# Reordered loads and tiles at the head of an adaLN layer, and its attention gate as sixteen columns

## The diff under test

- The load of the key weights is issued only once the second block of x has landed; before, it was issued right behind the value weights, ahead of that wait.
- The values of the first two blocks stand in front of the keys of both; the second block's transposes stand behind the fourth value tile. The square roots move with them: that of chunk 4 behind the second value tile, 5 behind the third, 6 and 7 behind the fourth, and 8 to 11 behind the first block's four key tiles.
- All eight half slabs for sa are issued ahead of the first query weights; before, the last three were issued behind them (and behind their wait for all of x's normalisation).
- The gate ga was formed as rows, already spread over 128 partitions, by 16 matmuls of 512 columns a slab with a replicated c. Now it is formed as sixteen columns like the other vectors (64 matmuls of one column a slab), the sign and floor are applied to those columns, and each quarter is spread to rows by four fp32 matmuls of ones with a diagonal. Each slab's tile stands one step earlier than before (steps 11 to 14), at the end of its step.

```diff
--- before.py
+++ after.py
@@ -55,14 +55,10 @@
         tiles = [("q", j + 1, r) for r in range(4)]
         if j in MOD_STEP:
             tiles.append(("m",) + MODS[MOD_STEP.index(j)])
-        if j == 12:
-            tiles.insert(2, ("m", GA_, 0))
-        if j == 13:
-            tiles.insert(1, ("m", GA_, 1))
-        if j == 14:
-            tiles.insert(0, ("m", GA_, 2))
+        if j >= 11:
+            tiles.insert(4 if j < 14 else 3, ("m", GA_, j - 11))
         put(tiles, 16 * j, 16)
-    put([("m", GA_, 3)] + [("wo", t) for t in range(4)], 240, 20)
+    put([("row", s) for s in range(4)] + [("wo", t) for t in range(4)], 240, 20)
     return plan
 
 
...
@@ -71,13 +67,15 @@
 
 
 
-HEAD = [t for b in range(4) for t in [("v", 4 * b + i) for i in range(4)]
-        + [("k", b, kh) for kh in range(4)]]
+HEAD = ([("v", tc) for tc in range(8)]
+        + [("k", b, kh) for b in range(2) for kh in range(4)]
+        + [t for b in (2, 3) for t in [("v", 4 * b + i) for i in range(4)]
+           + [("k", b, kh) for kh in range(4)]])
 SA_BEHIND = {("k", 1, 1): 0, ("k", 1, 3): 1, ("v", 9): 2, ("v", 11): 3,
              ("k", 2, 1): 4, ("k", 2, 3): 5, ("v", 13): 6, ("v", 15): 7}
 
-ROOTS = {("k", 0, 0): (4, 5), ("k", 0, 1): (6, 7), ("v", 5): (8,), ("v", 6): (9,),
-         ("v", 7): (10,), ("k", 1, 0): (11,), ("v", 9): (12,), ("v", 10): (13,),
+ROOTS = {("v", 1): (4,), ("v", 2): (5,), ("v", 3): (6, 7), ("k", 0, 0): (8,),
+         ("k", 0, 1): (9,), ("k", 0, 2): (10,), ("k", 0, 3): (11,), ("v", 9): (12,), ("v", 10): (13,),
          ("v", 11): (14,), ("k", 2, 0): (15,)}
 
 
...
@@ -171,17 +169,17 @@
     negmax = sb("negmax", [128, 2], F32, O_S + 3136)
     esum = sb("esum", [128, 2], F32, O_S + 3168)
     rsum = sb("rsum", [128, 2], F32, O_S + 3200)
-    junk = sb("junk", [128, 2, 128], F32, O_S + 3232)
+    ones = sb("ones", [128, 128], F32, O_S + 3232)
     csilb = sb("csilb", [128, 16], BF16, O_S + 4288)
     sab = sb("sab", [128, 16], BF16, O_S + 4320)
+    gac = sb("gac", [128, 3, 16], F32, O_S + 4352)
     bias = sb("bias", [128, 2, 4], F32, O_S + 4256)
 
 
     O_C = O_S + 4608
-    csib = sb("csib", [128, 16, 128], BF16, O_C)
+    gdi = sb("gdi", [128, 2, 4, 128], F32, O_C)
     wot = sb("wot", [128, 2, 512], F32, O_C)
     gacc = sb("gacc", [128, 512], F32, O_C)
-    ones = sb("ones", [128, 128], F32, O_C + 2048)
 
 
     O_H = O_C + 4096
...
@@ -443,16 +440,14 @@
         for s in range(4):
             load_ca(s)
         load_wb(0, wv, 0)
+        e.wait_ge(d_x[3], 32)
         load_wb(1, wk, 0)
-        e.wait_ge(d_x[3], 32)
-        for i in range(5):
+        for i in range(8):
             load_sa(i)
         e.wait_ge(ln_xh, 16)
         for i in range(2):
             e.dma_start(wq0[i][:, :, :], wq[1024 * i:1024 * (i + 1), 0:512]
                         .rearrange("(c p) n -> p c n", p=128)).then_inc(d_wq0, 16)
-        for i in range(5, 8):
-            load_sa(i)
         e.wait_ge(dt_mm, done("b", 1))
         load_wb(1, wq, 512)
         e.wait_ge(dt_mm, done("b", 0))
...
@@ -476,12 +471,12 @@
         load_mod(*MODS[7])
         e.wait_ge(dt_mm, done("m", *MODS[7]))
         load_wb(1, wq, 1536)
+        e.wait_ge(dt_mm, done("q", 11, 3))
+        load_mod(GA_, 0)
         for s in range(4):
-            if s == 0:
-                e.wait_ge(dt_mm, done("q", 11, 3))
-            else:
-                e.wait_ge(dt_mm, done("m", GA_, s - 1))
-            load_mod(GA_, s)
+            if s < 3:
+                e.wait_ge(dt_mm, done("m", GA_, s))
+                load_mod(GA_, s + 1)
             e.wait_ge(dt_mm, done("q", 12 + s, 3))
             e.dma_start(wos[:, s, :, :], slab(wo, s * 512)).then_inc(d_wo[s], 16)
 
...
@@ -583,19 +578,20 @@
                 s = tile[2]
                 e.wait_ge(d_wa[s], 16)
                 mm = columns(out, wa[s], csilb, 4)
-            elif tile[0] == "m" and tile[1] != GA_:
+            elif tile[0] == "row":
+                q = tile[1]
+                if lo == 0:
+                    e.wait_ge(one_ok, 1)
+                    e.wait_ge(ga_di, q + 1)
+                for kc in range(lo // 4, hi // 4):
+                    mm = e.matmul(out[:, kc * 128:(kc + 1) * 128], ones[:, :],
+                                  gdi[:, q % 2, kc, :], start=(kc == 0),
+                                  stop=(kc == 3), skip_group_check=True)
+            elif tile[0] == "m":
                 slot, count = landed(*tile)
                 if lo == 0:
                     e.wait_ge(d_wb[slot], count)
                 mm = columns(out, wb[:, slot], csilb, 4, lo, hi)
-            elif tile[0] == "m":
-                slot, count = landed(*tile)
-                if lo == 0:
-                    e.wait_ge(c_rep, 1)
-                    e.wait_ge(d_wb[slot], count)
-                for kc in range(lo, hi):
-                    mm = e.matmul(out, csib[:, kc, :], wb[:, slot, kc, :],
-                                  start=(kc == 0), stop=(kc == 15))
             elif tile[0] == "sa":
                 i = tile[1]
                 e.wait_ge(d_sah[i % 2], 16 * (i // 2 + 1))
...
@@ -661,7 +657,10 @@
             dense(tile)
             if tile in SA_BEHIND:
                 dense(("sa", SA_BEHIND[tile]))
-            if tile[0] == "k" and tile[1] < 3 and tile[2] >= 2:
+            if tile == ("v", 3):
+                for L in range(16, 32):
+                    ln1_tile(L)
+            if tile[0] == "k" and 1 <= tile[1] < 3 and tile[2] >= 2:
                 for L in range(8 * tile[2] - 16, 8 * tile[2] - 8):
                     ln1_tile(16 * (tile[1] + 1) + L)
         e.wait_ge(sa_bf, 1)
...
@@ -864,17 +863,11 @@
                             ALU.add).then_inc(dt_fr[t % 2], 1)
 
         def mod_columns(v, s):
-            row = {SA: 0, CA: 1, SB: 2, CB: 3}[v]
-            column_evict(("m", v, s), modc[:, row, 4 * s:4 * s + 4],
+            dst = gac[:, 0, :] if v == GA_ else modc[:, {CA: 1, SB: 2, CB: 3}[v], :]
+            column_evict(("m", v, s), dst[:, 4 * s:4 * s + 4],
                          1.0 if v in (CA, CB) else 0.0)
 
-        def replicate(dst, src, sig):
-
-            for kc in range(16):
-                ins = e.tensor_scalar(dst[:, kc, :], id_bf[:, :], 0.0,
-                                      src[:, kc:kc + 1], ALU.mult, ALU.add)
-            ins.then_inc(sig, 1)
-
+        e.memset(ones[:, :], 1.0).then_inc(one_ok, 1)
         e.wait_ge(c_sil, 1)
         e.wait_ge(d_c, 32)
         e.tensor_scalar(csilb[:, :], csil[:, :], 0.0, None, ALU.add).then_inc(c_bf, 1)
...
@@ -888,7 +881,6 @@
 
         ln1_block(0)
         e.wait_ge(d_k, 16)
-        replicate(csib, csil, c_rep)
         for s in range(4):
             mod_columns(CA, s)
             freed(e, "m", CA, s)
...
@@ -896,15 +888,17 @@
                 ln1_evict(L)
         ln1_block(1)
         for tile in HEAD:
-            if tile[0] == "k" and tile[1] < 3 and tile[2] >= 2:
+            if tile == ("v", 3):
+                for L in range(17, 32, 2):
+                    ln1_evict(L)
+                ln1_block(2)
+            if tile[0] == "k" and 1 <= tile[1] < 3 and tile[2] >= 2:
                 b, kh = tile[1:]
                 for L in range(8 * kh - 15, 8 * kh - 8, 2):
                     ln1_evict(16 * (b + 1) + L)
             if tile in SA_BEHIND:
                 i = SA_BEHIND[tile]
                 column_evict(("sa", i), modc[:, 0, 2 * i:2 * i + 2])
-            if tile == ("k", 0, 3):
-                ln1_block(2)
 
             if tile == ("k", 1, 3):
                 ln1_chunk(12)
...
@@ -942,35 +936,39 @@
             settle()
             return e.scalar_tensor_tensor(dst, sg, 1.0, src, ALU.subtract, ALU.mult)
 
-        def ga_evict(t, s):
+        def ga_gate():
+
+            x, sg, a = (gac[:, i, :] for i in range(3))
+            for s in range(4):
+                freed(e, "m", GA_, s)
+            mark(gate_row(a, x, sg))
+            settle()
+            mark(e.tensor_scalar(a, a, 0.25, None, ALU.max))
+            settle()
+            mark(e.scalar_tensor_tensor(a, sg, 1.0, a, ALU.subtract, ALU.mult))
+            settle()
+
+        def ga_diagonals(q):
+            if q >= 2:
+                e.wait_ge(dt_mm, done("row", q - 2))
+            for kc in range(4):
+                ins = e.tensor_scalar(gdi[:, q % 2, kc, :], id_bf[:, :],
+                                      gac[:, 2, 4 * q + kc:4 * q + kc + 1], None,
+                                      ALU.mult)
+            ins.then_inc(ga_di, 1)
+
+        def ga_evict(q):
+            t = IDX["row", q]
             e.wait_ge(dt_mm, t + 1)
-            dst = ga_b[:, s * 512:(s + 1) * 512]
-            for half in range(2):
-                part = dst[:, 256 * half:256 * (half + 1)]
-                src = bank(6 + t % 2)[:, 256 * half:256 * (half + 1)]
-                sg = junk[:, :, :].rearrange("p a b -> p (a b)")
-                ins = gate_row(part, src, sg)
-                if half == 0:
-                    mark(ins)
```

(36 more changed lines are left out.)

## What the kernel has to compute

```python
mod = (silu(c) @ wmod)                      # 2048 x 12288, six vectors of 2048
sa, ca, ga, sb, cb, gb = mod in six parts
ga = (2 * (ga >= 0) - 1) * max(|ga|, 0.25)  # gb likewise
h  = layernorm(x) * (1 + ca) + sa
x  = x + ga * local_attn(h)                 # 16 heads, 4 key heads, head width 128,
                                            # windows of 512 that see the window before
h  = layernorm(x) * (1 + cb) + sb
x  = x + gb * ffn(h)                        # weights rounded to fp8, width 6144
```

## The kernel as it stood

| | us |
|---|---|
| time, median of 3 runs | 3054.91 (3050.19 to 3407.46) |
| the profiled execution's own time | 3038.95 |
| its span on the slowest core | 3037.4 (cores: 3028.3 to 3037.4) |
| TensorE busy (matmuls) | 2855.7, 94% of the span |
| VectorE / ScalarE busy | 933.8 / 609.9 |
| TensorE busy from 0 to 62 us | 7.15 |
| from 62 to 125 us | 26.75 |
| from 125 to 165 us | 31.93 |
| from 165 to 310 us | 117.15 |
| from 700 to 886 us (end of attention) | 169.61 |
| from 1150 us to the end | 1874.68 of 1887 |

### One profiled run, no edit

One profiled execution on the slowest core, in us unless ns is written; L12 is line 12 of the kernel. 1 busy time (PEld: TensorE's weight loads), 2 busy tenths in 40 slices (PEclk: granted clock), 3 DMA queues, 4 the chain that ended last, 5 costly groups with the idle time before them and its releaser, 6 DMA issues.

```text
span 3037.4 us, 40510 instructions; the slowest of 8 cores (3028.3 to 3037.4 us)
## 1 busy us (share of the span) xinstructions
PE 2855.7 (94%) x15569; PEld 1379.3 (45%) x15808; DVE 933.8 (31%) x1850; ACT 609.9 (20%) x1158; POOL 159.9 (5%) x144
## 2 busy tenths in 40 slices
PE   1588999999899999999999999999999999999999
PEld 1244555555444444444444444444444444444444
DVE  3353878777766301112222011111111111101111
ACT  1121667766423320000000000000000000000000
POOL 1012000000000000000000000000000000000000
PEclk9998999999999999999999999999999999999999
DMA  9987454349436855666967666777365474935763
GB/s 168 194 128 90 62 69 72 57 68 128 112 142 159 147 66 35 49 56 42 82 72 53 93 82 88 92 99 56 28 44 40 30 50 32 63 21 71 94 89 73
DMA packets 259019, 242.91 MB, mean 80 GB/s; under 512 B 6032, under 2 KB 235536, under 8 KB 252432
## 3 DMA queue, kind: packets, MB, share of 16 engines
q0 software_dynamic: 227728, 146.91, 52.8%
q1 hardware_dynamic: 31104, 93.39, 9.9%
HBM read 500.42 MB, written 37.75 MB: 177 GB/s over the span
## 4 chain that ended last, share of the span: by engine, by line
PE 89%; DMA 4%; issue 2%; DVE 2%; another core or an unknown queue 1%; ACT 1%; POOL 0%; DVEq 0%; ACTq 0%; POOLq 0%; SPq 0%
PE PSf L801 22%; PE PSf L758 22%; PE PSf L766 22%; PE PSf L647 7%; PE PSf L638 5%; PE PSf L732 2%; PE PSf L717 2%; PE PSf L613 2%; DMA wa<-wmod 2%; DMA wb<-wmod 1%; PE PSf L695 1%; PE PSf L622 1%; PE PSf L546 1%; ACT s_p L1187 1%
## 5 line engine op out<-in xcount | busy, mean ns | idle before, releaser
L758 PE MATMUL PSf<-h2b,gu 128*128 128x512 bf16 x3011 | 690.0, 379 | 3.2
L766 PE MATMUL PSf<-h2b,gu 128*128 128x512 bf16 x3008 | 689.5, 379 | 3.4
L801 PE MATMUL PSf<-d,fuse 128*128 128x512 fp8e4 x3072 | 663.4, 379 | 2.3 <-DVE fuse L1053 2.3
L1053 DVE SCALAR_TENSOR_TENSOR fuse<-PSf,gsus,sy 128x512 bf16<-128x512 f32 x192 | 144.3, 751 | 1120.9 <-PE PSf L766 1116.6
L801 PEld LDWEIGHTS PSf<-d,fuse 128*128 128x128 bf16 x3072 | 300.4, 98 | 365.2 <-issue 3.3
L766 PEld LDWEIGHTS PSf<-h2b,gu 128*128 128x128 fp8e4 x3072 | 300.5, 98 | 362.5
L758 PEld LDWEIGHTS PSf<-h2b,gu 128*128 128x128 fp8e4 x3072 | 300.3, 98 | 361.9 <-issue 2.3
L1209 ACT ACTIVATE sy<-PSf,gsus 128x512 bf16<-128x512 f32 x192 | 132.0, 688 | 1487.7 <-PE PSf L758 1487.7
L647 PE MATMUL PSf<-wos,at 128*128 128x512 bf16 x999 | 229.6, 383 | 1.3
L1095 DVE TENSOR_TENSOR yt<-PSf,gb_b 128x512 f32<-128x512 f32 x64 | 44.3, 692 | 560.6 <-PE PSf L801 522.0
L1007 DVE TENSOR_REDUCE negmax<-PSf 128x1 f32<-128x640 f32 (+4 forms) x256 | 188.6, 737 | 58.6 <-PE PSf L705 57.2
(11 more groups left out here) (95 smaller groups left out, 1537.3 us busy)
## 6 DMA issues: line engine op xcount, KB each, us to landing
wb<-wmod POOLq DMA_DIRECT2D x12, 2048.0 KB, 20.6
gu<-gw POOLq DMA_DIRECT2D x24, 1024.0 KB, 19.1
gu<-uw POOLq DMA_DIRECT2D x24, 1024.0 KB, 29.7
d<-dw POOLq DMA_DIRECT2D x48, 512.0 KB, 11.4
xs<-x SPq DMA_DIRECT2D x16, 1024.0 KB, 13.6
x1c<-x SPq DMA_DIRECT2D x16, 1024.0 KB, 6.8
x1s<-x1c SPq DMA_DIRECT2D x16, 1024.0 KB, 5.0
yx<-x1s SPq DMA_DIRECT2D x64, 256.0 KB, 5.4
```

The costliest lines, as they stand in the source:

```text
L758: mm = e.matmul(bank(g % 2 * 2), gu8[:, p % 2, 0, kc, mi * 128:(mi + 1) * 128], h2b[tt][:, kc, :], start=(kc == 0), stop=(kc == 15))
L766: mm = e.matmul(bank(g % 2 * 2 + 1), gu8[:, p % 2, 1, kc, mi * 128:(mi + 1) * 128], h2b[tt][:, kc, :], start=(kc == 0), stop=(kc == 15))
L801: mm = e.matmul(bank(tc), fuse[:, m, tc * 128:(tc + 1) * 128], d8[g % 8][:, mi, :], start=(m == 0), stop=(m == NM - 1))
L1053: e.scalar_tensor_tensor(fuse[:, m, tt * 512:(tt + 1) * 512], bank(g % 2 * 2 + 1), gsus[:, 48 + m:49 + m], sy[:, g % 2, :], ALU.mult, ALU. ...
```

## Timing with the edit

The edit saved 1.4% of the run time.

| | us |
|---|---|
| time after, median of 4 runs | 3011.0 (2997.96 to 3024.26) |
| ratio to the kernel before | 0.9861, 95% interval 0.9835 to 0.9888 |
| the profiled execution's own time | 3023.31 |
| its span on the slowest core | 3021.8 (cores: 2984.1 to 3021.8) |
| VectorE / ScalarE busy | 926.3 / 609.7 |

The kernel became about 42 us faster (1.39% of 3052.6 us, the mean of the two runs of before at 3050.19 and 3054.91), and not 28. In the profiled execution after, cores 0 and 1 had a lower granted clock in the head than the other six (core 1 shows 0.81 from 139 to 240 us, core 3 shows 1.00), so stages are read on cores 2 to 7 and single rows on cores 3 and 6.

A forecast was written before the change was run, and what follows sets the result against it. The prediction took the head to be bound by arrivals, not TensorE. It summed 26 us from the head and 2 from the gate: 3054.9 - 28 = 3027 us, range 3006 to 3048.

The forecast's parts named there:

- the head: Program before attention: loads, normalisation, value and key tiles, shift slabs; removing three waits for one new wait should give 26 us.
- 2 from the gate: End of attention: narrow for wide gate matmuls; TensorE waits 12.3 us for VectorE's scaling there, so only 2 us counted.
- three waits of 32.8 us: Before attention, TensorE's waits for key weights (8.2 us), second block's normalisation (6.5) and sixth shift slab (18.1), all removed.
- a new one of 7 us: After the first four value tiles, a wait until the last normalisation at 119 us, with no key tiles left to run.
- The roots of the layer norm: Roots of chunks 4 and 5, behind the first key tile's eviction at 125.9 us, claimed to partly delay the second block's normalisation.
- The way to a slower time: Before attention, late key weights, x's third block and shift slabs crowd: 33 us of waits return, 7 us stays, 3062 us.

## Review

### Why the prediction named the direction and the head, and missed the gate

**The outcome and its causes.** The kernel went from about 3053 us (the mean of 3050.19 and 3054.91) to 3011.0, a ratio of 0.9861. The largest single cause is the place of three loads: the last three half slabs of the shift vector were issued behind the first query weights (and behind the wait in front of those, for all of x's normalisation), and TensorE stood still for 13.5 to 18.2 us in front of the sixth shift tile. Putting only these loads back into the old order in the changed kernel cost 18.2 us before attention began. The second cause is VectorE's arithmetic for the gate: in rows it took 3.84 us for each of four slabs, in VectorE's program order between the softmax operations. Leaving out that arithmetic alone, with the same wide matmuls at the same places, shortened the last 64 attention steps from 139.3 to 127.7 us; with the whole change they took 126.1, 13.0 less than before. The third is the load of the key weights: issued early again, it delayed the value weights by about 3 us (3.0 on one core, 2.6 as a mean) and cost 3.6 to 6.7 us from there to attention.

By stages the spans of cores 2 to 7 fell by 43.6 us: 5.4 at the start of the first value tile, 24.5 from there to attention, 13.0 in its last 64 steps and 2.3 behind them, against 1.6 lost elsewhere. The 2.3 were not traced to a cause. The 18.2 and 6.7 us of the two loads together come to 24.9, near the 24.5; kernels with the same head differ by 3.1 us in this stage, so that the agreement is this close is luck.

The forecast was 3027 us, 28 us less than before: 26 from the head of the program and 2 from the gate. The time came out inside its range of 3006 to 3048, with a drop half as large again as forecast: the head, its larger part, was well sized, and the width of the range took in what the gate and the start gave beyond it.

**The head, forecast at 26 us, was right in mechanism and nearly in size.** The forecast took away three waits of 32.8 us (for the key weights, for the second block's normalisation and for the sixth shift slab) and put in a new one of 7 us. From the first value tile to attention the time fell by 24.5 us. The keys and the sixth shift tile wait for nothing now, and the second block's normalisation, forecast to end at 119 us, let the transposes start at 116.0 us on one core and 119.2 on another. The new wait is 7.1 to 10.7 us over cores 2 to 7, 9.3 as a mean, a little longer than the 7: it is the first chunk's load and then VectorE's own statistics for four chunks, about 2.5 us each with the operations between them. The roots of the layer norm, which the forecast named, have left that chain.

**Left out: the start itself.** The forecast kept the first value tile at 97.2 us. It came at 92.2 on average. With the key weights issued right behind the value weights, the first value tile starts 13.3 us after the last slab before it, and without them 10.3 (one core; the means are 13.0 and 10.4). This is shown, and the rest of the 5.4 us is within the scatter of that start between kernels.

**The step that failed was the gate, counted as "only 2 us".** The forecast compared TensorE's matmuls, wide against narrow, and saw that TensorE waited 12.3 us for VectorE's scaling there. It took that wait as a reason to count little, as if it would stay, and didn't ask what VectorE was doing in that time. The sum that was wanted was VectorE's: 4 slabs of eight operations, 15.4 us, in a stage where each softmax step passes through VectorE, against 7.7 us after. The steps became 13.0 us shorter: the wait for the scaling fell by 8 us, from 14.5 to 6.5, and TensorE's gate matmuls in these steps from 16.4 to 12.9 us, in part because one slab of four had moved ahead of them. With the arithmetic alone left out the wait fell to 3.6 us. The Trainium skill ("DVE: scalar operands, raw-bit mode, write accounting and state across instructions", section 5, "Flops that outlive an instruction") says that VectorE's queue is one in-order queue; the trace of before agrees, since a softmax reduction whose scores TensorE had finished at 696.55 us starts only at 699.70, behind the last gate operation ahead of it in VectorE's program, which starts at 699.35.

**The way to a slower time did not come.** Crowding among the key weights, x's third block and the shift slabs was to give 33 us of waits back. The keys started with no wait, and the slabs waited 0.7 us at most on cores 2 to 7. With the key weights early some crowding does show, on the other side: the last shift slab then waits 4.0 us on one core (1.2 to 4.0 over cores 2 to 7).

**What stays open.** The order of values and keys, and the new places of the roots that go with it, were not run by themselves. With the key weights early, the new order and the slabs together gained 17.8 us from the first value tile to attention (196.8 to 179.0), and putting the slabs back costs 18.2; so the order gains little alone, within the 3 us of scatter, and seems to be what lets the key weights come late, which was not shown. At the end of attention the changed kernel still spends 7.7 us of VectorE on the gate (0.6 on evictions, 1.0 on the columns, 3.4 on diagonals, 2.7 on copies), against 2.7 without the arithmetic, and waits 2.9 us longer for the scaling, and is yet 1.6 us faster over these steps. On one core (3) the gate's matmuls in the stretch are 12.9 us against 16.4, and 39 output matmuls lie in it against 46, 9.6 us against 11.9: these two differences are larger than the longer wait. How much of that is work saved and how much is work moved to other steps was not separated by a run.

### What to carry to other kernels

When the profile says that engine A waits for engine B in a stage, price a change there first by what it takes from B's program, and only then by what it takes from A: add up B's operations between two releases. In a queue of loads, look for a load that has slack (here the query weights, issued at 209.5 us in the kernel before and first used at 276.8) standing ahead of one that is waited for; exchanging the two cost nothing here, for the query tiles still started without a wait for their weights. Arithmetic on a vector was cheaper here while it still lay across the partitions: four operations on sixteen columns took 1.0 us, and thirty-two on its rows took 15.4. Spreading the result to rows has its own price, which makes it 7.7 us in all.

### What was unexpected of the hardware

A load lands later because another is queued behind it. Both the value and the key weights come through GpSimd's queue, one after the other, and still the first landed 3.0 us later on core 3 when the second was issued with it (2.6 as a mean over cores 2 to 7). The bytes that the core's DMA engines moved from 80 to 130 us, in 40 slices of 1.25 us, show a difference at the end of that transfer. With the key weights early, and then with the whole change:

```profile
GB/s 135 146 184 172 142 156 156 170 151 150 143 179 134 148 129 158 279 371 342 279 297 332 319 274 283 276 187 149 119 181 282 380 100 192 171 152 240 238 251 249
...
GB/s 164 148 141 130 123 95 57 39 21 0 0 256 393 223 249 236 308 302 288 315 387 367 46 0 105 360 350 138 164 100 285 209 227 269 303 331 238 223 312 342
```

With the whole change the throughput falls from about 150 GB/s to nothing by 92 us, where the value weights have landed; with the key weights behind it stays near 150 up to 98. That the engines which finish their share early then go on with the next load, at the cost of the slower ones, would fit, but was not shown.

x's loads seem to be slowed by the weights as well. From the issue of the second block's first load to the start of its last statistics it takes 22.1 us as a mean over cores 2 to 7 with the key weights in flight, and 19.3 to 20.2 in the four kernels that load them later. The first chunk alone doesn't show it on core 3, where its statistics start 8.6 us behind the issue with the key weights early and 8.9 with the whole change. Neighbouring cores differ more than that: with the whole change the first chunk's statistics start 4.7 to 4.8 us behind the issue on cores 2, 4 and 6, and 7.9 to 8.9 on cores 3, 5 and 7. Why was not looked into. The Trainium skill ("DMA: Bandwidth & Descriptors", section "Queues, rings and completion order") says that each DMA engine takes turns between the queues that have work for it; the longer time with the key weights in flight agrees with that, for two queues, but doesn't show it.

The sixteen fp32 matmuls of 128 by 128 that spread the gate stand in the trace as 32 records of 296 ns (core 3, the last attention steps after):

```profile
L587 PE MATMUL PSf<-gdi,ones 128*128 128x128 f32 x32 | 6.2, 296 | 0.0
...
L587 PEld LDWEIGHTS PSf<-gdi,ones 128*128 128x128 f32 x32 | 4.5, 191 | 0.1
```

That is two for each instruction, and their weight loads take 191 ns where a bf16 one takes 98. Over four quarters they are 6.2 us as modelled. With the 256 narrow matmuls, an estimate of 8.9 us from the 6.7 of 192, that is about 15 us, little less than the 16.4 of the 64 wide matmuls that they replace: on TensorE's matmuls alone the forecast's 2 us was about right.
